# Temporal keys rotated in the queries' layout by VectorE and GpSimd, without fold transposes

**Profile.** The page is one execution under the profiler, slowest core; times in us unless marked ns, Lnnn a source line. Parts: engine busy times, 40 slices in busy tenths (PEclk is TensorE's granted clock), DMA queues, the critical chain, the costliest instruction groups (busy, mean ns, idle before and its releaser), DMA issues.

```text
span 639.1 us, 19975 instructions
## 1 busy us (share of the span) xinstructions
PE 515.0 (81%) x8256; PEld 443.9 (69%) x8256; DVE 452.8 (71%) x1302; ACT 324.3 (51%) x539; POOL 252.8 (40%) x199
## 2 busy tenths in 40 slices
PE   6489988888798888878888788887877736999991
PEld 5367766667677766776677677666756636999991
DVE  4866858979875889796948977784789566434444
ACT  2345864386367537836754485367543504333330
POOL 5501801441272142425503261173143470777751
PEclk9869989989997998999989898996995767999997
DMA  5000006300000100000001000000003013114314
GB/s 149 2 2 2 3 2 220 144 3 19 1 4 3 35 2 3 2 19 2 4 2 34 4 2 19 2 2 3 2 2 134 27 43 97 56 55 146 121 34 148
DMA packets 17847, 24.74 MB, mean 39 GB/s; under 512 B 2880, under 2 KB 12480, under 8 KB 17696
## 3 DMA queue, kind: packets, MB, share of 16 engines
q1 hardware_dynamic: 15264, 18.30, 9.2%
q0 software_dynamic: 2496, 5.18, 2.4%
HBM read 17.25 MB, written 9.33 MB: 42 GB/s over the span
## 4 chain that ended last, share of the span: by engine, by line
PE 45%; DVE 27%; ACT 11%; issue 8%; POOL 6%; DMA 2%; SPq 0%; DVEq 0%; ACTq 0%; POOLq 0%
PE turn L720 8%; PE score L1009 7%; PE small L1021 6%; DVE stats L1043 5%; PE small L904 3%; ACT k L651 3%; DVE rope L1164 3%; PE score L854 3%; PE score L796 3%; PE small L956 3%; POOL rstd L523 2%; PE turn L741 2%; POOL dispatched L570 2%; PE small L770 2%; PE score L860 2%
## 5 line engine op out<-in xcount | busy, mean ns | idle before, releaser
L523 POOL TENSOR_TENSOR rstd<-veps,mhalf 128x8 f32<-128x8 f32 x28 | 46.3, 1654 | 242.3 <-DVE veps L1086 224.7
L1193 DVE TENSOR_REDUCE top<-score 128x16 f32<-128x1024 f32 (+1 forms) x48 | 58.4, 1217 | 19.0 <-PE score L854 18.1
L720 PE MATMUL turn<-ident,prob 128*128 128x128 f32 x384 | 60.9, 309 | 12.9 <-ACT k L651 4.8
L720 PEld LDWEIGHTS turn<-ident,prob 128*128 128x128 f32 x384 | 48.8, 159 | 21.6 <-issue 10.1
L668 ACT ACTIVATE probT<-turn 128x512 f32<-128x512 f32 x64 | 35.8, 598 | 48.1 <-PE turn L720 48.0
L658 ACT ACTIVATE prob<-prob 128x1024 f32<-128x1024 f32 x48 | 50.0, 1057 | 19.6 <-DVE prob L1195 19.4
L1195 DVE TENSOR_TENSOR prob<-score,top 128x1024 f32<-128x1024 f32 x48 | 58.7, 1224 | 1.7
L1009 PE MATMUL score<-xT,w_now 128*128 128x128 f32 x368 | 50.6, 283 | 4.0 <-issue 2.9
L579 POOL DMA_INDIRECT answers<-y_sb,home x46 | 44.4, 966 | 21.2 <-DVE y_sb L1330 12.5
L706 ACT ACTIVATE hT<-score 128x512 f32<-128x512 f32 x46 | 27.6, 599 | 48.6 <-PE score L1009 48.5
L1009 PEld LDWEIGHTS score<-xT,w_now 128*128 128x128 f32 x368 | 46.3, 198 | 4.8 <-issue 4.4
(11 more groups left out here) (140 smaller groups left out, 1195.0 us busy)
## 6 DMA issues: line engine op xcount, KB each, us to landing
w_all<-in_w SPq DMA_DIRECT2D x2, 2048.0 KB, 14.3
dispatched<-in_slots_init SPq DMA_DIRECT2D x2, 1518.0 KB, 10.4
slots<-dispatched SPq DMA_DIRECT2D x6, 396.0 KB, 4.3
pairs<-answers SPq DMA_DIRECT2D x8, 256.0 KB, 3.8
ws<-in_w_s SPq DMA_DIRECT2D x4, 257.0 KB, 2.8
wt<-in_w_t SPq DMA_DIRECT2D x4, 257.0 KB, 2.7
vec<-in_vec_in SPq DMA_DIRECT2D x4, 256.0 KB, 3.8
out_x<-x_in SPq DMA_DIRECT2D x8, 128.0 KB, 1.9
```

The source lines that it names most:

```text
L523: nc.gpsimd.tensor_tensor(rstd[:, q.nth % 4, :], veps[:, q.nth % 4, :], mhalf[:, :], ALU.pow).then_inc(rstd_ready, 1)
L720: last = nc.tensor.transpose(turn[:, u % 2, j * P:(j + 1) * P], src, ident[:, :])
L1193: nc.vector.tensor_reduce(tops, mine, AX_X, ALU.max).then_inc(top_ready, 1)
```

**Old kernel.**

- time, median of 3: 638.13 us (637.9 to 642.11)
- the profiled execution: 640.86 us, span 639.1 us
- TensorE matmul busy: 515.0 us (81%)
- VectorE busy: 452.8 us (71%)
- ScalarE busy: 324.3 us (51%)
- GpSimd busy: 252.8 us (40%)
- chain that ended last: PE 45%, DVE 27%, ACT 11%, issue 8%, POOL 6%
- mean granted TensorE clock: 0.911

**Task.**

```python
def _rotary(x):
    ...
    x_rot = jnp.stack((-x2, x1), axis=-1).reshape(x.shape)
    return x * cos + x_rot * sin

def _attention(x, w_qkv, w_out, b_out):
    ...
    q = _rotary(q)
    k = _rotary(k)
    attn = jax.nn.softmax(jnp.einsum('bhid,bhjd->bhij', q, k) * scale, axis=-1)
    out = jnp.einsum('bhij,bhjd->bhid', attn, v)
    ...
for i in range(DEPTH):
    xs = _layernorm(x.reshape(b * t, p, d), ln_s_g[i], ln_s_b[i])
    x_s = _attention(xs, ...)
    xt = _layernorm((x + x_s).transpose(0, 2, 1, 3).reshape(b * p, t, d), ln_t_g[i], ln_t_b[i])
    x_t = _attention(xt, ...)
    x = _layernorm(x_s + x_t, ln_f_g[i], ln_f_b[i]) + x
```

**Patch.** Temporal keys are projected like queries, in one matmul per tile. VectorE shuffles and multiplies by the cosine, GpSimd multiplies by the sine and adds in SBUF, and ScalarE makes the four masked copies from there. The fold steps of the temporal halves leave TensorE's lists; spatial keys are treated as before. GpSimd's, VectorE's and ScalarE's lists keep their order.

```diff
     "PE": """
...
-        project.s10 glow.s03 turn.t00 fold.s10 values.t00 project.t00 score.s10 values.s10 more.s10 fold.t00
-        score.s11 more.s11 head.s10 lead.s10 score.t00 tail.s10 head.s11 mix.s10 more.t00 tail.s11 lead.s11
+        project.s10 glow.s03 turn.t00 fold.s10 values.t00 project.t00 score.s10 values.s10 more.s10         score.s11 more.s11 head.s10 lead.s10 score.t00 tail.s10 head.s11 mix.s10 more.t00 tail.s11 lead.s11
...
-        values.t10 fold.t10 score.t10 glow.s07 glow.s06 more.t10 turn.s00+ project.s00+ fold.s00+ values.s00+
+        values.t10 score.t10 glow.s07 glow.s06 more.t10 turn.s00+ project.s00+ fold.s00+ values.s00+
...
 @block.gpsimd, step "project"
+                        if q.kind == POOLED:
+                            n = POOLED_TILE[tile] + 1
+                            pool.wait_ge(k_swapped, n)
+                            z = rope2[:, 2 * tile % 4, :].rearrange("p (s n) -> p s n", n=length)
+                            nc.gpsimd.tensor_tensor(z, z, table[:, 1, None, :].broadcast_to([P, BANK // length, length]),
+                                                    ALU.mult).then_inc(k_sine, 1)
+                            pool.wait_ge(k_sine, n)
+                            pool.wait_ge(k_cosine, n)
+                            nc.gpsimd.tensor_tensor(rope1[:, 2 * tile % 4, :], rope1[:, 2 * tile % 4, :], rope2[:, 2 * tile % 4, :],
+                                                    ALU.add).then_inc(k_sum, 1)
                         pool.wait_ge(swapped, tile + 1)
...
 @block.scalar, step "part"
+                            rotated = rope1[:, 2 * (tile0 + t) % 4, :]
...
-                            last = nc.scalar.activation(dst, turn[:, u % 2, :], ACT.Copy, scale=mask)
-                        last.then_inc(turn_free[u % 2], 1)
+                            last = nc.scalar.activation(dst, rotated, ACT.Copy, scale=mask)
+                        if q.kind == POOLED:
+                            last.then_inc(k_masked, 1)
...
 @block.tensor, step "project"
-                            if j == 0:
+                            if j == 0 and q.kind != T:
                                 for c in range(4):
...
 @block.vector, step "project"
-                        key_times(rope1, 2 * tile, 0).then_inc(rope_done, 1)
-                        key_times(rope2, 2 * tile, 1).then_inc(rope_done, 1)
+                        if q.kind == POOLED:
+                            nc.vector.stream_shuffle(rope2[:, 2 * tile % 4, :], score[:, 2 * tile % 4, :], SWAP).then_inc(k_swapped, 1)
+                            times(rope1, 2 * tile, 0).then_inc(k_cosine, 1)
+                            dve.wait_ge(k_cosine, POOLED_TILE[tile] + 1)
+                            dve.sem_inc(rope_done, 2)
+                        else:
+                            key_times(rope1, 2 * tile, 0).then_inc(rope_done, 1)
+                            key_times(rope2, 2 * tile, 1).then_inc(rope_done, 1)
```

More of the change, by code:

```diff
@@ L89 @@
 S, T, C, F, E = "s", "t", "c", "f", "e"
+POOLED = T
 TAKES = {
@@ L137 @@
         glow.s02@0 out.s00@0 turn.s10@0 project.s10@0 turn.t00@0 fold.s10@0 project.t00@0 values.t00@0
-        score.s10@0 more.s10@0 fold.t00@0 values.s10@0 score.s11@0 head.s10@0 more.s11@0 lead.s10@0 head.s11@0
+        score.s10@0 more.s10@0 values.s10@0 score.s11@0 head.s10@0 more.s11@0 lead.s10@0 head.s11@0
         score.t00@0 tail.s10@0 mix.s10@0 more.t00@0 tail.s11@0 lead.s11@0 mix.s11@0 out.s10@0 glow.s00@0
-        head.t00@0 tail.t00@0 lead.t00@0 mix.t00@0 turn.t10@0 project.t10@0 out.t00@0 fold.t10@0 score.t10@0
+        head.t00@0 tail.t00@0 lead.t00@0 mix.t00@0 turn.t10@0 project.t10@0 out.t00@0 score.t10@0
         more.t10@0 turn.e00@0 logits.e00@0 values.t10@0 place.e00@0 head.t10@0 lead.t10@0 tail.t10@0 mix.t10@0
@@ L262, in fold_units, with pooled_tiles @@
     return out
+def pooled_tiles():
+    first = sorted(q.proj // 2 for key, q in STEPS.items() if key[0] == "project" and key[2] == POOLED)
+    return {tile + t: 2 * n + t for n, tile in enumerate(first) for t in range(2)}
 FOLD = fold_units()
+POOLED_TILE = pooled_tiles()
 def plan(engine):
@@ L395, in metaformer @@
         q_sine = sem("q_sine")
+        k_swapped = sem("k_swapped")
+        k_cosine = sem("k_cosine")
+        k_sine = sem("k_sine")
+        k_sum = sem("k_sum")
+        k_masked = sem("k_masked")
         score_full = sem("score_full")
@@ L636, in _ @@
                 elif q.step == "part":
-                    fold = STEPS["fold", q.layer, q.kind, q.half, 0]
+                    if q.kind != POOLED:
+                        fold = STEPS["fold", q.layer, q.kind, q.half, 0]
+                    tile0 = STEPS["project", q.layer, q.kind, q.half, 0].proj // 2
                     for t in range(2):
-                        u = fold.turns + t
+                        if q.kind != POOLED:
+                            u = fold.turns + t
+                            rotated = turn[:, u % 2, :]
+                        else:
+                            rotated = rope1[:, 2 * (tile0 + t) % 4, :]
                         cols = slice(t * BANK, (t + 1) * BANK)
@@ L644, in _ @@
                             act.wait_ge(score_full, 2 * past + t + 1)
-                        act.wait_ge(turn_full, u + 1)
+                        if q.kind == POOLED:
+                            act.wait_ge(k_sum, POOLED_TILE[tile0 + t] + 1)
+                        else:
+                            act.wait_ge(turn_full, u + 1)
                         for e in range(2 if q.kind == S else 4):
@@ L650, in _ @@
                                 dst, mask = k4[:, e, cols], hmask[:, 2 + e:3 + e]
-                            last = nc.scalar.activation(dst, turn[:, u % 2, :], ACT.Copy, scale=mask)
-                        last.then_inc(turn_free[u % 2], 1)
+                            last = nc.scalar.activation(dst, rotated, ACT.Copy, scale=mask)
+                        if q.kind == POOLED:
+                            last.then_inc(k_masked, 1)
+                        else:
+                            last.then_inc(turn_free[u % 2], 1)
                 elif q.step in ("soft", "rest"):
@@ L826, in _ @@
                             pe.wait_ge(score_free, 2 * unit - 1)
-                        for t in range(tiles):
-                            wait_read(pe, turn_free, FOLD[proj // 2 + t])
+                        if q.kind == POOLED:
+                            pe.wait_ge(k_masked, POOLED_TILE[proj // 2 + tiles - 1] + 1)
+                        else:
+                            for t in range(tiles):
+                                wait_read(pe, turn_free, FOLD[proj // 2 + t])
                         pe.wait_ge(rope_sum, proj // 2 + tiles)
@@ L837, in _ @@
                         if q.kind == T:
-                            wait_read(pe, turn_free, FOLD[proj // 2 + 1])
+                            pe.wait_ge(k_masked, POOLED_TILE[proj // 2 + 1] + 1)
                             pe.wait_ge(rope_sum, proj // 2 + 2)
@@ L1171, in _ @@
                         if tile >= 2:
-                            dve.wait_ge(turn_full, FOLD[tile - 2] + 1)
+                            if tile - 2 in POOLED_TILE:
+                                dve.wait_ge(k_masked, POOLED_TILE[tile - 2] + 1)
+                            else:
+                                dve.wait_ge(turn_full, FOLD[tile - 2] + 1)
                         dve.wait_ge(proj_full, 2 * tile + 1)
-                        key_times(rope1, 2 * tile, 0).then_inc(rope_done, 1)
-                        key_times(rope2, 2 * tile, 1).then_inc(rope_done, 1)
+                        if q.kind == POOLED:
+                            nc.vector.stream_shuffle(rope2[:, 2 * tile % 4, :], score[:, 2 * tile % 4, :], SWAP).then_inc(k_swapped, 1)
+                            times(rope1, 2 * tile, 0).then_inc(k_cosine, 1)
+                            dve.wait_ge(k_cosine, POOLED_TILE[tile] + 1)
+                            dve.sem_inc(rope_done, 2)
+                        else:
+                            key_times(rope1, 2 * tile, 0).then_inc(rope_done, 1)
+                            key_times(rope2, 2 * tile, 1).then_inc(rope_done, 1)
                         if tile >= 2:
```

**Estimate beforehand.** No single engine was taken as full; a chain of waits over VectorE, with GpSimd's rstd between, bounds the second temporal half. 4.5 + 3.8 + 2.7 + 1 - 1.5 is 10.5 us, so 648.5 us, between 641 and 655.

**Effect.**

| | before | after |
|---|---|---|
| time, median of 4 | 640.12 us (637.9 to 642.17) | 655.03 us (651.68 to 656.91) |
| profiled execution, span | 640.86, 639.1 us | 653.52, 651.6 us |
| TensorE busy | 515.0 us | 508.0 us |
| VectorE busy | 452.8 us | 461.5 us |
| GpSimd busy | 252.8 us | 293.4 us |

What follows compares the result with a forecast made beforehand.

Steps and rivals of the forecast that it cites:

- The direction: Whole kernel: slower by over 1% with chance 0.78, within 1% 0.15, faster by over 1% 0.07.
- VectorE's shuffles: Temporal key path on VectorE: shuffle and its wait cost about 0.1 us per tile, some 1 us where it counts.
- Layers 0 to 2, second half: Second temporal half: added GpSimd passes delay rstd by about 1.5 us a layer, 4.5 us in three.
- Last layer: Second temporal half: no idle time ahead of rstd, so 3.8 us falls in front of the final normalisation.
- First half: Layers 0 to 2: second tile's keys reach ScalarE 0.9 us late, 2.7 us in three layers.
- The gain of 1 to 2 us from earlier transposes: TensorE: earlier head transposes may win back 1 to 2 us; the sum takes off 1.5 us.
- the rival: Late rstd absorbed by earlier-released softmax work, head and tail transposes shortened: about 636 us; no chance of its own given.

**Why the prediction was right in direction and near in size.**

**The direction and the main cause were right.** The main cause of the slowdown is that GpSimd, which works through its list in order, gets four more passes of 1.28 us in the second temporal half of each layer and so starts rstd, the short operation of the final normalisation, late, while VectorE and the next layer wait for it. In layers 1, 2 and 3 the stage that ends with that rstd grew by 1.92, 1.92 and 4.01 us. With the new key path in the first half alone it grew by 0.05, 0.00 and 0.01 us. With GpSimd's key passes of the second half left out and all else kept, these stages and that of layer 0 grew by 7.0 us less, of 12.47 us, and the kernel took 649.58 us instead of 655.03 us. With four more passes a layer put into the old kernel, which took 641.04 us beside it, it took 657.14 us, and the four stages grew by 16.0 us.

**The total was low by about 3 us.** 648.5 us was forecast, on a base of 638.13 us, with a loss of 10.5 us. The ratio of 1.0213 is 13.6 us on that base, or 651.7 us; the measured median of 655.03 us, beside 640.12 us for the old kernel, lies at the very end of the range of 641 to 655 us. The step of the sum that failed is a missing one, 2.7 us in layer 0 (below), with a gain of 1.5 us taken off that did not come; 1 us that it counted for VectorE's shuffles added nothing. So the errors cancel in part, and that the total came within 3 us is in part luck.

**Layers 0 to 2, second half: forecast 1.5 us each.** Measured 1.92 us up to the start of rstd in layers 1 and 2, of which about 0.25 us comes back by the next rstd, so 1.7 us. The size was nearly right: 5.2 us of new passes, less 1.22 us of an earlier start and 2.05 us of idle time, is 1.92 us.

**VectorE's shuffles: forecast 0.1 us a tile, 1 us in all.** With GpSimd's key passes taken out the stage was 0.24 us longer than in the old kernel, in two tiles, so the size fits. But in the changed kernel rstd waits for GpSimd and not for VectorE, so in the second halves of layers 1 to 3 this cost lies beside the longer wait and adds nothing.

**Last layer: forecast 3.8 us, measured 4.01 us.** The two bias passes ahead of rstd left no idle time to absorb anything, as forecast; 5.2 us of new passes less 1.17 us of an earlier start is 4.0 us. With these two passes moved behind rstd the stage was as short as in the old kernel, 4.1 us less. That didn't become a faster kernel (654.72 us): with the passes beside VectorE's short operations (shift took 1.80 us instead of 0.15 us) a later stage took 1.7 us more, and the rest can't be told from the spread of the experts' part.

**First half: forecast 2.7 us in three layers, 0.5 us between the two profiled executions, and nearer the forecast over all traces.** The delay of 0.9 us on ScalarE, which waits there for GpSimd's rotated keys, was there to the tenth in layer 1. Between the two profiled executions the stages of the three layers moved by +1.21, +0.32 and -0.99 us, so that in layers 1 and 2 the delay isn't seen in full at the stage's end. But one pair can't settle it: the same first half took 46.73 us in layer 2 of the old kernel and 45.43 us in the old kernel with more passes in its second half. The mean of the six traces with the new path in the first half is above that of the two traces without it by 1.05, 0.86 and 0.58 us, 2.5 us in all. In layer 0 the six (45.47 to 45.85 us) lie clear of the two (44.63 and 44.64 us); in layer 2 they overlap, so there it stays open.

**Left out altogether: layer 0.** Its second-half stage grew by 4.62 us, 2.7 us more than those of layers 1 and 2. TensorE paused there for 2.51 us inside a matmul group (0.66 us before), and the projection behind it took 5.37 us instead of 3.67 us, at a granted clock of 0.57 in its first 2 us. The pause came with the new instruction list and not with the key path of that half: it was 3.06 us when the second half was put back to the old path. It went away when three bulk transfers of 5 MB in all were issued one layer later: the stage took 17.93 us, as those of layers 1 and 2 do, instead of 21.41 us. The kernel took 651.62 us, 3.4 us less, which the spread of the runs doesn't set apart. So the pause belongs to those transfers. That TensorE waited for its own next instructions is well supported but not shown by a run of its own: in all six kernels with a pause at this place, the old one too, a 16 KB transfer of the instruction queue lands in it or shortly ahead of it, and TensorE goes on 1.2 to 1.6 us after it; in the changed kernel it started at 111.24 us, 0.1 us after TensorE had fallen silent. The trace doesn't name the engine that such a transfer serves. The Trainium skill, Runtime: NRT & Kernel Launch, section Instruction fetch mechanics, says that an engine's sequencer fetches the next instructions by DMA while the current ones run, which would fit, and calls the cost mostly hidden; if this is that cost, it was not hidden here, with 2.51 us of standstill.

**The gain of 1 to 2 us from earlier transposes did not show, nor did the rival.** The rival was that the freed TensorE time would absorb the late rstd. Instead TensorE reached the end of its layer sooner and waited 7.05 us for the next layer's x_nrm (layer 1):

```profile
256.92 1.97 PE L754 MATMUL turn<-ident,x_nrm 128*128 128x128 f32 x8 [7.05 <-DVE x_nrm L1151]
```

The granted clock fell to 0.50, the lower level of 1.2 GHz, within this wait, and was still there in the first 3.9 us of the work behind it. Either half of the change was enough for that: the wait was 5.33 us with GpSimd's key passes left out (the transposes gone, rstd nearly on time), 5.48 us in the old kernel with more GpSimd passes (the transposes kept, rstd late), and 1.23 us with the second half on the old path, where the clock stayed at 1.00. The spatial stage behind it took 33.29 us at a mean clock of 0.90, against 31.96 us at 0.99 before. In other layers the old kernel had such a stretch itself (35.08 us at 0.86 in one stage, where the new kernel had 32.65 us at 0.90), so over this pair of executions it came to nothing. The Trainium skill, TensorE: Matmul & The Clock Gate, section What's actually happening, has the same two levels, with the lower one after idleness; the trace agrees. What a filler of the right length would bring stays open: one that took 9.20 us kept the clock at 1.00 but overran the wait, and the kernel took 665.13 us.

**What to carry to other kernels.**

Before work is moved to an engine that looks idle, find the short operations of that engine on which others wait, and count the idle time ahead of each: here 2.05 us in three layers and none in the last, against 5.2 us of new work less 1.2 us of an earlier start. Work taken off an engine that wasn't what the stage waited for (128 transposes here) gave nothing back, and left that engine idle long enough to lose its clock. Divide two traces into stages at an operation that both have, and compare the lengths: one such table separated a queue, a pause and the noise of the clock, which the whole times could not. A difference of a microsecond in a stage needs more than one trace on each side: the first-half stages looked unchanged in one pair and 2.5 us longer over eight traces.

**What the runs showed of the hardware.**

- VectorE operations on SBUF got slower while GpSimd's tensor operations ran: x_nrm (eight passes, two SBUF inputs) took 2.18 us alone, 3.20 us beside the end of GpSimd's rotation, 4.27 us in the old kernel with more passes, and 7.44 us beside the end of the rotation and the two bias passes; veps (128x8) took 0.60 and 1.20 us instead of 0.17 us, and shift 1.80 us instead of 0.15 us. The cosine products, read from PSUM, stayed at 0.67 us. The Trainium skill, SBUF — State Buffer, section SBUF: two separate sides, says that VectorE and GpSimd share a pair of ports, which the one that starts first holds for the whole instruction, if the VectorE operation runs in a two-port mode, or has two SBUF inputs while GpSimd's reads SBUF. The slow x_nrm agrees with that. Where rstd ended later than x_nrm or within 0.1 us of it, as in layer 1 and in the last layer, this lengthening cost next to nothing by itself.
- TensorE paused for 2.45 to 3.06 us in the middle of a matmul group in layer 0, in five kernels with the new instruction list, while 5 MB were moving; the old list paused for 0.66 us, and not at all with more GpSimd passes. The pause ended 1.2 to 1.6 us after a 16 KB transfer of the instruction queue. That transfer had landed 0.7 and 1.2 us ahead of the matmul group in the two kernels without a pause, 0.2 us ahead of it in the kernel with the short pause, and after the group's start in the five with a long one.
- The experts' part, with the same instructions, took 114.68 us in one run and 119.42 us in another, at granted clocks of 0.92 and 0.87. A gain of a few us needs a look at the stages.
